# A Mamba block and an FP4 feed-forward in one kernel: identity and W_in loaded ahead of the other constants, and each weight piece given its own place in the engines' orders

## The diff under test

The load of the constants is cut in two: the identity (the first 128 columns) stays where the whole stood, and the columns up to `q_one` are loaded after W_in and the first pieces; the 640 columns behind `q_one` (used only as room for the scan `qs`, which the kernel writes itself) are no longer loaded. Readers of the identity wait for `ident_in`. The splitting of W_in moves on ScalarE from slot -14 to -16, ahead of `tile_norm`, and on VectorE from -15 to -16. Each step of each weight piece gets its own line (`if s == ...`) with a slot and a place of its own. The lists are also cut at another point, so that most lags grow by one and the loop has 67 slots instead of 68. Beside this some operations of the repeating part stand in another order: some on VectorE, and `spread_rows` of c now ahead of that of b on TensorE.

```diff
+NLOAD = CONSTS["q_one"][1]
-FIRST_SLOT, LAST_SLOT = -16, 52
+FIRST_SLOT, LAST_SLOT = -16, 51
...
             sp.dma_start(xf[:], x_v[0]).then_inc(xf_in.sem, 16)
-            sp.dma_start(cst[:], consts).then_inc(consts_in.sem, 16)
+            sp.dma_start(ident, consts[:, 0:P]).then_inc(ident_in.sem, 16)
             sp.dma_start(win_raw, w_in_t).then_inc(win_in.sem, 16)
             sp.dma_start(qsrc["x"][:], w_gu_v[0]).then_inc(wx_in.sem, 16)
             sp.dma_start(qsrc["h"][:], w_down_v[0]).then_inc(wh_in.sem, 16)
+            sp.dma_start(cst[:, P:NLOAD], consts[:, P:NLOAD]).then_inc(consts_in.sem, 16)
             sp.dma_start(wbc_t[:], w_bc_t).then_inc(wproj_in.sem, 16)
...
# TensorE
                         pe.wait_ge(*wproj_in.done(0))
+                        pe.wait_ge(*consts_in.done(0))
...
-                if (i := gu_piece(s, -13, 0)):
-                    transpose_gu(i, (0, 0, 0, 0, 0, 0, 0, 0, 0, 1, 1, 1)[i.n])
+                if s == -14:
+                    transpose_gu(Piece(0), 0)
+                if s == -14:
+                    transpose_gu(Piece(1), 0)
+                if s == -13:
+                    transpose_gu(Piece(2), 0)
...
-                if (t := tile(s, -11)):
-                    free_t(t.n, c_rep_set)
-                    spread_rows(t, b_rep, b_rep_set, 0, b_ps)
...
+                if (t := tile(s, -11)):
+                    free_t(t.n, da_set)
+                    spread_rows(t, c_rep, c_rep_set, 1, c_ps)
                 if (k := chunk(s, -5)):
                     ...
                     chunk_hq(k)
                 if (t := tile(s, -11)):
-                    free_t(t.n, da_set)
-                    spread_rows(t, c_rep, c_rep_set, 1, c_ps)
+                    free_t(t.n, c_rep_set)
+                    spread_rows(t, b_rep, b_rep_set, 0, b_ps)
...
-            pe.wait_ge(*consts_in.done(0))
+            pe.wait_ge(*ident_in.done(0))
             for s in range(FIRST_SLOT, LAST_SLOT):
                 step(s)
...
# ScalarE
-                if s == -14:
+                if s == -16:
                     split_win()
...
# VectorE, the order of these (each with lags one smaller before)
-                if (k := chunk(s, -8)):
-                    x_scales(k)
-                if (k := chunk(s, -10)):
-                    chunk_m(k)
-                if (k := chunk(s, -4)):
-                    final(k)
+                if (k := chunk(s, -5)):
+                    final(k)
+                if (k := chunk(s, -11)):
+                    chunk_m(k)
+                if (k := chunk(s, -9)):
+                    x_scales(k)
...
-                if s == -15:
+                if s == -16:
                     split_win()
...
-                if (i := gu_piece(s, -14, 0)):
-                    w_scales("x", i.n)
-                if (i := gu_piece(s, -14, 1)):
-                    w_scales("x", i.n)
+                if s == -16:
+                    w_scales("x", 0)
+                if s == -15:
+                    w_scales("x", 1)
+                if s == -15:
+                    w_scales("x", 2)
+                if s == -14:
+                    w_scales("x", 3)
```

More of the change, by code:

```diff
@@ L338, in step @@
             def step(s):
-                if (i := gu_piece(s, 1, 1)) and i.n:
-                    load_gu(i)
-                if (t := tile(s, -3)) and t.n:
+                if s == 1:
+                    load_gu(Piece(4))
+                if s == 2:
+                    load_gu(Piece(7))
+                if s == 6:
+                    load_down(Piece(1))
+                if s == 6:
+                    load_gu(Piece(9))
+                if s == -7:
+                    load_gu(Piece(1))
+                if s == 2:
+                    load_gu(Piece(8))
+                if (k := chunk(s, 12)):
+                    store(k)
+                if s == 6:
+                    load_gu(Piece(10))
+                if s == 6:
+                    load_gu(Piece(11))
+                if s == 1:
+                    load_gu(Piece(5))
+                if s == 0:
+                    load_gu(Piece(2))
+                if s == 1:
+                    load_gu(Piece(6))
+                if (t := tile(s, -4)) and t.n:
                     load_tile(t)
-                if (k := chunk(s, 2)):
+                if (k := chunk(s, 5)):
                     load_chunk(k)
[L345 to L350, removed]
+                if s == 0:
+                    load_gu(Piece(3))
             for s in range(FIRST_SLOT, LAST_SLOT):
@@ L921, in step @@
+                if s == -11:
+                    magnitude("x", 5)
                 if (t := tile(s, -13)):
                     conv_tap(t, 1, 1)
+                if s == -10:
+                    gu_high(Piece(6))
+                if (k := chunk(s, -6)):
+                    gate(k, 1)
+                if (k := chunk(s, -7)):
+                    negate("x", WX + k.n)
+                if s == -8:
+                    negate("x", 11)
+                if s == -7:
+                    gu_high(Piece(11))
@@ new lines, in step @@
+                if s == -13:
+                    gu_high(Piece(1))
+                if (t := tile(s, -13)):
+                    keep_tail(t, 2, 0)
+                if s == -16:
+                    split_win()
+                if s == -9:
+                    magnitude("x", 10)
+                if (k := chunk(s, -10)):
+                    copy_ut(k)
+                if s == -9:
+                    negate("x", 10)
+                if (k := chunk(s, -6)):
+                    gate(k, 2)
+                if (t := tile(s, -13)):
+                    conv_tap(t, 2, 0)
@@ L959, in step @@
                 if (t := tile(s, -11)):
-                    soft_abs(t)
+                    soft_one(t)
+                if s == -11:
+                    gu_high(Piece(4))
+                if (t := tile(s, -11)):
+                    soft_log(t)
+                if s == -12:
+                    negate("h", 0)
+                if (t := tile(s, -12)):
+                    silu_u(t, 2)
+                if s == -10:
+                    negate("x", 8)
+                if s == -12:
+                    make_bias()
@@ new lines, in step @@
+                if (t := tile(s, -12)):
+                    silu_u(t, 0)
+                if (k := chunk(s, -7)):
+                    xq_high(k)
+                if s == -14:
+                    negate("x", 1)
+                if s == -10:
+                    magnitude("x", 8)
+                if s == -13:
+                    magnitude("h", 0)
+                if (t := tile(s, -10)):
+                    weigh_u(t, 1)
+                if s == -11:
+                    negate("x", 6)
+                if s == -13:
+                    magnitude("x", 3)
@@ new lines, in step @@
+                if s == -14:
+                    magnitude("x", 1)
+                if s == -10:
+                    gu_high(Piece(7))
+                if (t := tile(s, -10)):
+                    weigh_u(t, 0)
+                if s == -6:
+                    copy_down(Piece(1))
+                if s == -13:
+                    negate("x", 3)
+                if s == -13:
+                    gu_high(Piece(2))
+                if s == -11:
+                    magnitude("x", 6)
+                if (t := tile(s, -11)):
+                    repeat_d(t)
@@ new lines, in step @@
+                if s == -12:
+                    negate("x", 4)
+                if (t := tile(s, -10)):
+                    q0_high(t)
+                if (t := tile(s, -11)):
+                    repeat_c(t, 0)
+                if (t := tile(s, -14)):
+                    keep_tail(t, 0, 0)
+                if (t := tile(s, -12)):
+                    silu_u(t, 1)
+                if (t := tile(s, -12)):
+                    gate_z(t, 0, 0)
+                if s == -12:
+                    magnitude("x", 4)
@@ new lines, in step @@
+                if s == -10:
+                    negate("x", 9)
+                if s == -10:
+                    gu_high(Piece(8))
+                if (t := tile(s, -11)):
+                    repeat_b(t)
+                if s == -9:
+                    gu_high(Piece(9))
+                if (t := tile(s, -11)):
+                    decay(t, 1)
+                if (t := tile(s, -12)):
+                    silu_u(t, 3)
+                if (t := tile(s, -14)):
+                    conv_tap(t, 0, 0)
@@ L962, in _ @@
+                if (k := chunk(s, -7)):
+                    gate(k, 0)
+                if (t := tile(s, -11)):
+                    copy_c(t, 1)
+                if s == -10:
+                    magnitude("x", 9)
+                if s == -14:
+                    negate("x", 2)
+                if s == -14:
+                    magnitude("x", 2)
+                if s == -12:
+                    negate("x", 5)
             logs()
@@ new lines, in step @@
+                if (k := chunk(s, -6)):
+                    round_up("h", WH + k.n)
```

(162 more changed lines are left out.)

482 lines of the change are left out of this document (206 added, 276 removed).

## The program it belongs to

```python
def _L0_attn_ref(x, W_in, conv_w, conv_b, W_x, W_dt, b_dt, A_log, D, W_out):   # x is layernormed
    xi, z = jnp.split(x @ W_in.T, 2, axis=-1)              # 512 channels each
    xc = conv_general_dilated(xi^T, conv_w, causal, 4 taps, per channel) + conv_b
    u = silu(xc^T)
    Bm, Cm = jnp.split(u @ W_x.T, 2, axis=-1)              # 16 states each
    delta = softplus(u @ W_dt.T + b_dt)
    dA, dB = exp(delta * -exp(A_log)), delta * Bm
    h_t = dA_t * h_(t-1) + u_t * dB_t ;  y_t = sum_n h_t * C_t     # scan over 1024 positions
    return ((y + u * D) * silu(z)) @ W_out.T

def _L0_ffn_ref(x, w_gate, w_up, w_down):                  # x is layernormed, hidden size 704
    # fp4_linear rounds both operands to FP4 values in blocks of 16 with a scale each
    return fp4_linear(silu(fp4_linear(x, w_gate)) * fp4_linear(x, w_up), w_down)

x = x + _L0_attn_ref(_layernorm(x), ...)
x = x + _L0_ffn_ref(_layernorm(x), ...)
```

## Baseline

| | |
|---|---|
| median of 3 executions | 579.95 us (579.47 to 581.39) |
| the profiled execution, time / span | 579.32 us / 577.5 us |
| TensorE, VectorE, ScalarE, GpSimd busy | 526.7, 504.7, 349.6, 275.1 us |
| mean granted TensorE clock | 0.975 |
| granted clock 15-30, 30-45, 45-60 us | 0.90, 0.73, 0.69 |
| constants / xf / W_in loads | 1,176 / 512 / 1,024 KB |
| TensorE busy, 0 to 110 us | 75.0 us |
| VectorE busy, 15 to 90 us | 67.8 of 75 us |

### One profiled run, no edit

How to read it: one execution, slowest core, us unless ns; L and a number is a source line. 1 busy time by engine, 2 the same in 40 slices (tenths; PEclk the granted TensorE clock), 3 DMA queues, 4 the chain that set the end, 5 groups by cost and what they waited for, 6 DMA issues and landing times.

```text
span 577.5 us, 10630 instructions
## 1 busy us (share of the span) xinstructions
PE 526.7 (91%) x3318; PEld 468.2 (81%) x3318; DVE 504.7 (87%) x1185; ACT 349.6 (61%) x788; POOL 275.1 (48%) x373
## 2 busy tenths in 40 slices
PE   1667778999999999999999999999999999999885
PEld 1455568879988898989988898889888998899774
DVE  5889897999799988998799979999899879888873
ACT  4367657755696448755785558745865577345331
POOL 1255535634465346634564345633763426644641
PEclk9976999999999999999999999999999999999997
DMA  7120210100000100010000100010000000000000
GB/s 277 54 80 20 73 38 1 46 2 8 12 20 19 56 19 19 19 54 13 20 10 19 56 20 19 19 56 20 19 10 18 21 10 20 20 27 11 20 11 27
DMA packets 16232, 18.55 MB, mean 32 GB/s; under 512 B 1584, under 2 KB 15536, under 8 KB 15920
## 3 DMA queue, kind: packets, MB, share of 16 engines
q1 hardware_dynamic: 16176, 17.87, 9.6%
HBM read 13.67 MB, written 4.19 MB: 31 GB/s over the span
## 4 chain that ended last, share of the span: by engine, by line
PE 75%; DVE 11%; issue 7%; ACT 6%; POOL 1%; ACTq 0%; DVEq 0%; POOLq 0%
PE ffn L481 18%; PE proj L392 13%; PE ffn L503 12%; PE tr L464 8%; PE proj L406 5%; PE y L448 4%; PE tr L456 2%; PE tr L488 2%; PE tr L423 2%; DVE u L1004 2%; PE tr L432 1%; PE tr L434 1%; PE tr L470 1%; ACT hq_hi L818 1%; PE y L450 1%
## 5 line engine op out<-in xcount | busy, mean ns | idle before, releaser
L1437 POOL TENSOR_TENSOR xq_sum<-xq_sum,xq_neg 128x256 f32<-128x256 f32 x44 | 36.6, 831 | 149.4 <-DVE xq_sum L1162 84.8
L812 ACT ACTIVATE sg<-ffn 128x256 f32<-128x256 f32 (+1 forms) x96 | 34.4, 359 | 89.4 <-PE ffn L481 89.2
L1431 POOL TENSOR_TENSOR hq_nrm<-hq_src,hq_inv 128x704 f32<-128x704 f32 x34 | 50.4, 1483 | 48.2 <-DVE hq_inv L1140 48.2
L1004 DVE SCALAR_TENSOR_TENSOR u<-proj,prm,u 128x511 f32<-128x511 f32 (+2 forms) x96 | 70.5, 734 | 2.1 <-ACT u L670 1.6
L1437 POOL TENSOR_TENSOR hq_sum<-hq_sum,hq_neg 128x704 f32<-128x704 f32 x34 | 48.0, 1411 | 35.6 <-DVE hq_sum L1162 35.6
L481 PE MATMUL ffn<-wgu_hi,xq_hi 128*128 128x512 f32 (+1 forms) x192 | 62.0, 404 | 0.8 <-DVE wd_lo L1190 0.8
L464 PE MATMUL tr<-wout_t,yg 128*128 128x256 f32 x256 | 61.0, 381 | 0.0
L392 PE MATMUL proj<-xn_hi,win_hi 128*128 128x512 f32 x128 | 45.4, 437 | 13.9 <-DVE u L1004 4.9
L481 PE MATMUL ffn<-wgu_hi,xq_lo 128*128 128x512 f32 (+1 forms) x192 | 56.5, 375 | 0.0
L481 PE MATMUL ffn<-wgu_lo,xq_hi 128*128 128x512 f32 (+1 forms) x192 | 56.4, 375 | 0.0
L464 PEld LDWEIGHTS tr<-wout_t,yg 128*128 128x128 f32 x256 | 46.2, 190 | 5.0
(11 more groups left out here) (167 smaller groups left out, 1540.8 us busy)
## 6 DMA issues: line engine op xcount, KB each, us to landing
xf<-in_x SPq DMA_DIRECT2D x8, 512.0 KB, 3.7
xr<-in_x SPq DMA_DIRECT2D x32, 128.0 KB, 2.1
out<-xr SPq DMA_DIRECT2D x32, 128.0 KB, 1.7
xq_src<-in_w_gu SPq DMA_DIRECT2D x12, 128.0 KB, 2.0
cst<-in_consts SPq DMA_DIRECT2D x1, 1176.0 KB, 6.4
u<-in_w_in_t SPq DMA_DIRECT2D x1, 1024.0 KB, 8.4
hq_src<-in_w_down SPq DMA_DIRECT2D x2, 352.0 KB, 5.8
wout_t<-in_w_out_t SPq DMA_DIRECT2D x1, 512.0 KB, 9.4
```

What stands on the lines that cost most here:

```text
L812: act.activation(sg[:, 256 * g:256 * g + GW[g]], ffn_b[g % 2][:, 0:GW[g]], ACT.Silu).then_inc(sg_set[g].sem, 1)
L1004: dve.scalar_tensor_tensor(dst, proj_b[b][:, 0:TILE - i], param("conv_w")[:, k:k + 1], dst, ALU.mult, ALU.add).then_inc(conv[m].sem, 1)
L1431: pool.tensor_tensor(qnrm[q][:], qsrc[q][:], qinv[q][:].unsqueeze(2).broadcast_to([P, QSH[q], BLK]), ALU.mult).then_inc(q_norm[q].sem, 1)
L1437: pool.tensor_tensor(qsum[q][:], qsum[q][:], qneg[q][:].unsqueeze(2).broadcast_to([P, QSH[q], BLK]), ALU.mult).then_inc(q_done[q].sem, 1)
```

## Timing with the edit

The edit cost 1.5% of the run time.

The changed kernel takes 588.26 us (median of 4, 587.58 to 591.16), the kernel before beside it 579.71 us: ratio 1.0151, 95% interval 1.0111 to 1.0192. It is slower by 8.6 us. The profiled execution is the slowest of the four, 591.16 us with a span of 589.4 us and a mean granted clock of 0.961; before it was 579.32 us, 577.5 us and 0.975. So about 3 us of what the two traces show apart belong to this execution and not to the kernel.

What follows compares the result with a forecast made beforehand. The prediction took the middle as bound by TensorE's unchanged matmuls, the start as shrinkable, with VectorE nearly full until about 90 us; gains of 1.4, 2 and 1 us made about 4.4 us, giving 575.5 us, range 569 to 582.

Steps and rivals of the forecast that it cites:

- W_in lands earlier: Start, load of W_in: with 64 KB of constants left ahead, it lands about 2.8 us earlier, near 7.8 us.
- The first projection 1.4 us earlier: Start: W_in's low part no longer delays x's low part; projection starts near 15.0 instead of 16.44 us, 1.4 us gained.
- Pieces 0 and 1 fill the idle time of VectorE, 2 us: First 15 us: weight pieces 0 and 1, about 2.1 us each on VectorE, leave its full stretch behind: 2 us gained.
- Better places for the later pieces, 1 us: Start, weight pieces after 0 and 1: better places for their steps gain 1 us.
- The way to the other side: Repeating part: new order makes TensorE wait 0.2 us more in 32 chunks, 6.4 us, time near 582; slower 0.19.

## Looking back

### Why the prediction was wrong

The prediction was 575.5 us (569 to 582), faster with a chance of 0.68. The kernel took 588.26 us against 579.71.

**The main cause is the new order of the work in the start.** With the changed orders up to slot -4 and the old ones from there on the kernel took 587.59 us, ratio 1.0104 to the kernel before (1.0058 to 1.0151): 6.0 us of the loss. The new order of the repeating part, with the old start, took 582.88 us, ratio 1.0034 (1.0003 to 1.0066): 2.0 us. The new loads alone cost nothing measurable (ratio 1.0016, 0.9983 to 1.0049).

**W_in lands earlier: right in direction, less than half in size.** The prediction had it 2.8 us earlier; it landed 7.3 instead of 8.4 us after its issue, 1.1 us earlier, and its split began at 9.49 instead of 10.77 us. The estimate divided the bytes that no longer stand ahead of it by 400 KB per us, as if the rate stayed the same. It did not: from 4 to 7 us the loads moved 177, 221 and 264 GB/s, where they moved 364, 433 and 408 before. That is 543 KB less, which makes 1.4 us at 400 GB/s (an estimate). Why the rate was lower is not shown; with the new loads alone W_in also took 7.3 us.

**The first projection 1.4 us earlier: wrong.** The trace shows it at 17.51 us instead of 16.44. ScalarE splits W_in first and normalises the tile after it; as W_in came at 9.5 us and not at 7.8, the norm began at 11.30 us and the transposes at 13.51 instead of 11.01. That the low part of W_in no longer delays the projection was right: it was ready at 13.7 us. The step that failed is the chain that decides in its place, from W_in through the split, the norm, the transposes and the two parts of x. The transposes start 1.6 us later than the 11.9 us of the prediction, and from there to the first projection the chain takes 4.0 us (13.51 to 17.51), where the prediction left 3.1 (11.9 to 15.0). Even with W_in at 7.8 us as predicted the projection would have gained about 0.5 us and not 1.4 (an estimate). With the norm put first again the kernel took 586.57 us (ratio 1.0099), a small gain that the intervals do not separate from none.

**Pieces 0 and 1 fill the idle time of VectorE, 2 us: they fill it, and nothing is gained.** VectorE is busy 9.70 us instead of 7.84 in the first 15 us, as said. But the prediction counted busy time as if the start were bound by VectorE's sum. The trace speaks against that: VectorE, nearly full before, now idles and is busy 11.27 instead of 14.48 us from 60 to 75 us. The pieces come earlier for a time: TensorE transposes piece 0 at 16.16 us (24.12 before), piece 6 at 50.68 (56.62) and piece 8 at 65.88 (69.65), but the last, piece 11, at 88.78 (88.43). Meanwhile the first tile's work is late: its first product behind the scans (chunk_m, `kk` times `qq`) starts at 66.36 instead of 60.11 us and the first gate_up at 102.62 instead of 96.92. Nor do earlier pieces help by themselves: with piece 8 moved behind chunk_m the last piece came at 83.31 us, 5.1 us earlier than before, and the first gate_up at 97.16. That the chain through the first tile and chunk sets the end of the start fits these times; no run holds that chain alone apart.

**Better places for the later pieces, 1 us: wrong in sign where it was tested.** Piece 8 stood ahead of the first chunk_m. Its rounding waited on VectorE behind the scales of piece 9, which waited for a load that SyncE issued behind 512, 128 and 352 KB, after a wait of 8.4 us for the buffer of tile 2; so TensorE stood still for 2.87 us. The first chunk_m started 6.3 us later than before, at 66.36 instead of 60.11 us; this wait and the 0.5 us of the piece's own matmuls are about half of that, and TensorE was 3.2 us late already when the wait began (63.0 against 59.8 us). With this piece behind chunk_m the kernel took 585.84 us (ratio 1.0094), 2.4 us less. The other suspected place, the second piece of w_down ahead of a gate_up, was not at fault: with it put back the kernel took 591.66 us (ratio 1.019), and the wait for its low part only moved and grew from 1.53 to 2.69 us.

**The clock was left out of the sum.** TensorE's granted clock falls to 1.2 GHz (0.50) for stretches of the start, and for longer ones in the kernel after:

```profile
40.00:45.00 5.00, 1.87 (x10) 1.74 (x10) 2.38 (x9) 2.79 (x9) 1.81 (x5) 0.50 0.00 0
45.00:50.00 5.00, 2.71 (x11) 1.94 (x12) 4.25 (x12) 3.35 (x8) 1.24 (x2) 0.50 0.10 31
50.00:55.00 5.00, 4.74 (x15) 3.66 (x14) 5.00 (x6) 4.75 (x10) 2.53 (x2) 0.50 0.09 26
55.00:60.00 5.00, 3.16 (x19) 2.31 (x18) 4.93 (x12) 4.36 (x11) 3.01 (x3) 0.96 0.18 59
60.00:65.00 5.00, 1.90 (x6) 1.05 (x6) 4.01 (x10) 2.76 (x6) 2.48 (x3) 0.73 0.54 172
65.00:70.00 5.00, 4.12 (x14) 3.64 (x15) 4.00 (x12) 2.18 (x5) 2.17 (x3) 0.50 0.08 26
```

From 60 to 65 us TensorE is busy for 1.90 of 5 us, the clock falls, and the work from 65 to 70 us runs at half rate. The kernel before was busy for 3.94 us in the same stretch and kept 1.00. The wait for piece 8 did not start this fall. It ran from 63.0 to 65.9 us, and the clock had fallen before it:

```profile
61.50:62.00 0.50, 0.50 (x4) 0.41 (x3) 0.50 (x1) 0.50 (x2) 0.50 (x1) 1.00 0.74 255
62.00:62.50 0.50, 0.50 (x4) 0.25 (x2) 0.50 (x2) 0.49 (x2) 0.05 (x1) 0.76 0.88 337
62.50:63.00 0.50, 0.50 (x2) 0.00 (x0) 0.16 (x1) 0.27 (x1) 0.00 (x0) 0.50 0.55 195
```

What stood ahead of the fall were waits of 1.73 us (for piece 7) and 1.22 us (for the low part of x). With piece 8 behind chunk_m the same two waits took 1.79 and 1.22 us, TensorE was busy for 1.99 us from 55 to 60 us, and the clock stayed at 1.00 up to 80 us. So no run shows that the move of piece 8 kept the clock up. The granted clock of a stretch is a mean of 0.5 and 1, so the windows up to 130 us give the time at half clock: 37.8 us in the profiled execution after, 20.4 us before, and 10.2 us with piece 8 behind chunk_m. From 60 to 75 us alone, busy time times clock is 6.7 us after and 11.1 before: by this estimate 4.4 us of work at full rate that has to be done later.

This is read from single executions, and the clock also differs between executions of one kernel: the median of the mean clock was 0.966 in the four of the changed kernel and 0.976 in the 41 of the kernel before that ran beside the experiments, and the five with 0.970 among the latter took 584.1 to 585.4 us, against 579.2 to 583.4 for the sixteen with 0.976, nine of them below 580. Within the kernels the time rises by 2.7 us for each 0.01 of clock lost (a line through all 101 executions, each kernel about its own mean), so the difference of 0.01 would stand for about 2.7 of the 8.6 us. That is an estimate, and it does not tell how much of the clock is a cause and how much follows from the waits. The Trainium skill, "TensorE: Matmul & The Clock Gate", Part 1, says that "the default state is throttled, and activity releases the throttle", and the traces agree. After an idle start the first transposes of the changed kernel (at 13.51 us) took 421 ns each, where the same matmuls took 272 ns at 113.66 us, and the matmuls of the first projection took 628 to 775 ns each up to 20.5 us and 397 ns at 21.4. From 40 to 55 us 0.50 is granted. The column of the granted clock shows 1.00 up to 25 us nevertheless, in both kernels, and the matmuls' own times contradict it before 20 us; so the times at half clock above leave out this first stretch. The same section says that the same kernel can be granted the full clock at different points from run to run. That also agrees: two kernels that are alike up to the gate_up of chunk 1 (the changed kernel, and the one with the second piece of w_down put back) had their first chunk_m at 66.36 us (granted clock 0.65 from 45 to 60 us) and at 64.14 us (0.73).

**The way to the other side was named, with the wrong mechanism.** The prediction saw the way to a slower kernel in the repeating order, as a wait of 0.2 us in each of 32 chunks, 6.4 us in all. That order cost 2.0 us, and not by such waits: with the new repeating order alone TensorE's waits from 157 us on came to 11.0 us, against 11.8 before, and 2.5 of the 3.3 us by which its trace is longer lie behind the start of tile 7. What takes them there stays open. The rest of the loss came from the part that was expected to gain.

**What stays open.** No single edit of the start gives the 6.0 us back. Piece 8 behind chunk_m gave 2.4 us, the norm first 1.7 us, and both together took 586.78 us (ratio 1.0105), no gain over one of them. With the new places of all pieces in the old order of everything else the kernel took 591.98 us (ratio 1.0169), and with the old places in the new order 599.86 us (ratio 1.031). Neither is faster than the changed kernel, so it is not settled how the 6.0 us divide between the places of the pieces and the order of the operations around them.

### What to carry to other kernels

In a start in which several engines pass small items around, the busy sum of the fullest engine need not be the limit. Before work is moved into an idle stretch, look for what stands behind it in the order of every engine that it crosses, and for the load that the last of them waits for. Filling an early gap brought nothing here, and neither did a last piece that came 5.1 us earlier, at 83.31 us: the first gate_up came at 97.16 us, against 96.92 before. Look in the traces for the item whose delay reaches the end of the start (here the first chunk fits best), and do not take the one that looks last for it.

The parts of an order that were worked out for each other can mix badly: of the two swaps by kind of work one was clearly slower than both kernels (599.86 us) and the other not faster than either (591.98 us). To find where an order loses, cut the program in time (the list of one kernel up to a slot, that of the other behind it); this gave two parts that added up, where the swap by kind of work did not. And compare several executions before two single traces are compared: here the trace of the changed kernel was its slowest of four and that of its best variant the fastest of ten.

### What the runs showed of the hardware

TensorE begins at half rate here, and the profile's column of the granted clock does not show it: it has 1.00 in the first 15 us, but the first eight transposes of a tile took 421 ns each in both kernels, and the same matmuls 272 ns each later (at 107 us in the kernel before, at 113.7 us in the changed one). Up to 20 us the clock is better read from the matmuls' own times.

The clock then fell more than once in the start, and not in the same places in executions whose work up to there was alike or nearly so. In the changed kernel it was 0.50 from 40 to 55 us and again from 62.5 to 72.5 us; the second fall came after waits of 1.73 and 1.22 us and before the wait of 2.87 us began. With the same two waits (1.79 and 1.22 us) it stayed at 1.00 in the kernel with piece 8 behind chunk_m. The time of an execution goes with its clock, whichever follows the other: the kernel before took 578.74 to 585.39 us with mean clocks from 0.970 to 0.985, and a difference of 1 to 2 us between two edits of the start cannot be told from that in four executions.

A load issued behind others on one queue came late well away from the first microseconds: the 128 KB of piece 9, issued at 59.24 us behind 512, 128 and 352 KB, let VectorE begin only at 63.58 us, 4.3 us after its issue, while the median of such a load of 128 KB is 2.0 us from issue to landing. And fewer bytes ahead of a load did not bring it forward by their share: with 1,112 KB less ahead of it W_in landed 1.1 us earlier, since the loads moved only 177 to 264 GB/s from 4 to 7 us, against 364 to 433 before.
